# A decoder block's self-attention: the value projection in 128-token split matmuls, its result staged and moved across partitions by DMA

**Profiler page.** The page is one execution under the profiler, slowest core; times in us unless marked ns, Lnnn a source line. Parts: engine busy times, 40 slices in busy tenths (PEclk is TensorE's granted clock), DMA queues, the critical chain, the costliest instruction groups (busy, mean ns, idle before and its releaser), DMA issues. The chain is left out here.

```text
span 886.6 us, 15683 instructions
## 1 busy us (share of the span) xinstructions
PE 811.4 (92%) x4884; PEld 566.3 (64%) x4884; DVE 597.5 (67%) x1388; ACT 455.8 (51%) x927; POOL 361.7 (41%) x300
## 2 busy tenths in 40 slices
PE   3499999999899999899999996799998589999998
PEld 2266566665565665665665556566655468888887
DVE  5579588597397696596795657567684765555554
ACT  4477566486386575475675454154645342323322
POOL 5055555455355455355455565157675130000000
PEclk9799999999899999899999997599999579999999
DMA  4111201202102102002012027300000000000000
GB/s 145 36 43 24 61 15 35 48 19 55 27 20 51 35 20 67 16 19 66 20 25 61 18 54 167 109 0 1 1 1 0 1 0 1 13 0 12 0 12 12
DMA packets 38209, 29.01 MB, mean 33 GB/s; under 512 B 13536, under 2 KB 37344, under 8 KB 38000
## 3 DMA queue, kind: packets, MB, share of 16 engines
q1 hardware_dynamic: 38128, 28.03, 12.4%
HBM read 10.19 MB, written 1.05 MB: 13 GB/s over the span
## 5 line engine op out<-in xcount | busy, mean ns | idle before, releaser
L323 POOL TENSOR_TENSOR p_sum<-p_sum,probs 128x512 f32<-128x512 f32 x128 | 163.8, 1280 | 137.7 <-ACT probs L365 134.4
L426 DVE TENSOR_REDUCE neg_max<-scores 128x1 fp32r<-128x512 f32 x256 | 173.3, 685 | 64.4 <-PE scores L566 63.0
L365 ACT ACTIVATE probs<-scoresT 128x512 f32<-128x512 f32 x256 | 152.6, 597 | 85.1 <-PE scoresT L608 78.1
L584 PE MATMUL out_and_sum<-probs,vals_self 128*64 128x256 f32 x1024 | 140.3, 396 | 0.0
L320 POOL TENSOR_TENSOR p_sum<-probs 128x512 f32<-128x512 f32 x64 | 81.7, 1277 | 126.0 <-ACT probs L365 126.0
L604 PE MATMUL scoresT<-qk 128*128 128x512 f32 x256 | 115.4, 451 | 5.5 <-issue 5.5
L566 PE MATMUL scores<-qk 128*128 128x512 f32 x256 | 103.3, 406 | 8.8 <-DMA qk<-qk 8.4
L608 PE MATMUL scoresT<-q_lo,keys_ones 128*128 128x512 f32 x256 | 103.3, 403 | 8.1 <-ACT q_lo L384 6.5
L584 PEld LDWEIGHTS out_and_sum<-probs,vals_self 128*64 128x64 f32 x1024 | 62.7, 137 | 65.7 <-issue 25.2
L1239 ACT ACTIVATE gate<-g 128x512 f32<-128x512 f32 x72 | 42.9, 597 | 118.1 <-PE u L1360 118.1
L1314 DVE TENSOR_TENSOR hidden<-gate,u 128x512 f32<-128x512 f32 x72 | 49.3, 687 | 76.9 <-ACT gate L1239 76.7
(11 more groups left out here) (204 smaller groups left out, 1446.4 us busy)
## 6 DMA issues: line engine op xcount, KB each, us to landing
qk<-qk SPq DMA_DIRECT2D x128, 64.0 KB, 2.0
keys_ones<-qk SPq DMA_DIRECT2D x128, 64.0 KB, 2.0
ctx_rep<-in_ctxT SPq DMA_DIRECT2D x4, 616.0 KB, 7.6
up<-in_up SPq DMA_DIRECT2D x2, 1024.0 KB, 6.8
x_res<-in_x SPq DMA_DIRECT2D x4, 256.0 KB, 3.5
down<-in_down SPq DMA_DIRECT2D x1, 1024.0 KB, 8.9
out<-x_res SPq DMA_DIRECT2D x4, 256.0 KB, 2.3
attn<-in_wqT SPq DMA_DIRECT2D x1, 512.0 KB, 5.3
```

The source lines that it names most:

```text
L323: pool.tensor_tensor(total, total, probs[:, ml % PB, :], ALU.add)\
L365: act.activation(probs[:, ml % PB, :], st[:, ml % 2, :], ACT.Exp, scale=DH ** -0.5).then_inc(p_ready, 1)
L426: dve.tensor_reduce(neg_max[:, ml // KB % 4, ml % KB * GT:ml % KB * GT + 1], sc[:, ml % 2, :], AX.X, ALU.max, negate=True).then_inc(max_re ...
L584: pe.matmul(ov[DH * odd:DH * odd + DH, gl % 2, 0:HALF], vals[:, gl, b, :], probs[:, (gl * KB + b) % PB, HALF * odd:HALF * odd + HALF], sta ...
```

**Old kernel.**

| | before |
|---|---|
| median of 3 runs | 885.4 us (883.1 to 888.08) |
| profiled execution, its span | 888.41 us, 886.6 us |
| PE busy | 811.4 us, 92% |
| DVE busy | 597.5 us, 67% |
| ACT busy | 455.8 us, 51% |
| POOL busy | 361.7 us, 41% |
| queue q1: packets, MB, share of 16 engines | 38128, 28.03, 12.4% |
| mean granted TensorE clock | 0.948 |

**Task.**

```python
def _L0_attn_ref(x, wq, wk, wv, wo):          # here x is layernorm(x): (4, 512, 128); w*: (1024, 128)
    xq = jnp.einsum('bsh,oh->bso', x, wq)
    xk = jnp.einsum('bsh,oh->bso', x, wk)
    xv = jnp.einsum('bsh,oh->bso', x, wv)
    xq = xq.reshape(bsz, N_HEADS, seqlen, HEAD_DIM)   # 16 heads, 64 features
    ...
    scores = jax.nn.softmax(jnp.einsum('bhid,bhjd->bhij', xq, xk) * SCALE, axis=-1)
    out = jnp.einsum('bhij,bhjd->bhid', scores, xv)
    out = out.reshape(bsz, seqlen, N_HEADS * HEAD_DIM)
    return jnp.einsum('bso,ho->bsh', out, wo)
```

**Patch.** The values of 128 tokens by 512 features are made by three float32r matmuls (high by high, low by high, high by low), with `wv_hi` and `wv_lo` split once at the start by ScalarE and GpSimd. ScalarE copies the result to `staged`, tokens on the partitions. From there the DMA queue sends it to `vals`, four transfers of 32 partitions a group, each partition in four pieces of 256 bytes. The value jobs stand at steps 20, 22, 26 and 28, and GpSimd's sum `x_part` is gone.

```diff
--- before.py
+++ after.py
@@ -124,7 +124,7 @@
 
 PAIRS = C // 2
 JOBS = {1: ("xt", 0), 2: ("wo", 0), **{4 + 2 * i: ("qk", i) for i in range(PAIRS)},
-        20: ("v", 0), 24: ("v", 1), 28: ("v", 2), 31: ("v", 3)}
+        20: ("v", 0), 22: ("v", 1), 26: ("v", 2), 28: ("v", 3)}
 ORDER = list(JOBS.values())
 FIRST_JOBS = [j for j in ORDER if j[0] != "wo"]
 
@@ -164,11 +164,12 @@
     x = t["x"]
     xn = sb("xn_part", [P, PT // P, D], F32)
     xT_hi, xT_lo = sb("xT_hi", [P, PT], F32R), sb("xT_lo", [P, PT], F32R)
-    x_part = sb("x_part", [P, PT], F32)
 
     w_hi = t["wqk_hi"]
     w_lo = t["wqk_lo"]
     wvT, woT = sb("wvT", [P, C * DH], F32), sb("woT", [P, C // 2, D], F32)
+    wv_hi, wv_lo = sb("wv_hi", [P, C * DH], F32R), sb("wv_lo", [P, C * DH], F32R)
+    staged = sb("staged_vals", [P, 2, KB, 4, DH], F32)
     qk = [sb(f"qk{s}", [P, 2, HG, C, GT], F32R) for s in range(2)]
     q_lo = [sb(f"q_lo{s}", [P, HG, C, GT], F32R) for s in range(2)]
     keys_ones = sb("keys_ones", [P, 2, POS], F32R)
@@ -200,7 +201,8 @@
     dve_chain = sem("dve_chain")
     xn_ready, xT_hi_ready, xT_ready = sem("xn_ready"), sem("xT_hi_ready"), sem("xT_ready")
     w_hi_ready, w_ready, w_rest_ready, ones_ready = sem("w_hi_ready"), sem("w_ready"), sem("w_rest_ready"), sem("ones_ready")
-    x_part_ready = sem("x_part_ready")
+    wv_hi_ready, wv_ready = sem("wv_hi_ready"), sem("wv_ready")
+    vals_landed = [sem(f"vals_landed{s}") for s in range(2)]
     job_full, hi_ready, qk_ready = sem("job_full"), sem("hi_ready"), sem("qk_ready")
     v_ready, ident_ready = sem("v_ready"), sem("ident_ready")
     x_added = sem("x_added")
@@ -283,13 +285,30 @@
             sp.wait_ge(ones_ready, 5)
             for g in range(4):
                 double_queries(g)
+            def values_across(g):
+
+                part, gl = g // HG, g % HG
+                rows = slice(gl % 4 * GT, gl % 4 * GT + GT)
+                sp.wait_ge(v_ready, part * 4 + 2 * (gl // 4) + 2)
+                if g >= HG:
+                    sp.wait_ge(ov_full, g - HG + 1)
+                if g >= 2:
+                    sp.wait_ge(vals_landed[g % 2], g // 2 * 64)
+                for j in range(4):
+                    sp.dma_start(vals[j * GT:j * GT + GT, gl], staged[rows, gl // 4, :, j, :]).then_inc(vals_landed[g % 2], 16)
+
             for g in range(PARTS * HG):
                 keys_down(g)
                 ahead = g - g % HG + 2 * ((g + 2) % HG) + (HG if g % HG >= HG - 2 else 0)
-                if (g + 2) % HG < HG // 2:
-                    for q in (ahead, ahead + 1):
-                        if 4 <= q < PARTS * HG:
-                            double_queries(q)
+                for q in (ahead, ahead + 1):
+                    if (g + 2) % HG < HG // 2 and 4 <= q < PARTS * HG:
+                        double_queries(q)
+                if g == 0:
+                    values_across(0)
+                    values_across(1)
+                for v in (ahead - 2, ahead - 1):
+                    if 1 <= (g + 2) % HG <= HG // 2 and 0 <= v < PARTS * HG:
+                        values_across(v)
 
             sp.wait_ge(job_full, jobs_before(PARTS - 1))
             for name in EARLY:
@@ -303,11 +322,6 @@
             pool.memset(keys_ones[:].bitcast(F32), 1.0).then_inc(ones_ready, 1)
             pool.memset(ones[:], 1.0).then_inc(ones_ready, 1)
             pool.memset(neg_max[:].bitcast(F32), 0.0).then_inc(ones_ready, 1)
-
-            def whole_tokens(target):
-                pool.wait_ge(xT_ready, target + 1)
-                pool.tensor_tensor(x_part[:], xT_hi[:].bitcast(F32), xT_lo[:].bitcast(F32), ALU.add)\
-                    .then_inc(x_part_ready, 1)
 
             def sum_probs(m, g, ml):
 
@@ -328,11 +342,10 @@
                     ahead = k + LAG_ST
                     if has_next or ahead < STEPS:
                         sum_probs(part * STEPS + ahead, part * HG + ahead // KB, ahead)
-                    if k == 6 and has_next:
-                        whole_tokens(part + 1)
 
             weights_low(pool, range(2, len(WEIGHT_PIECES)))
-            whole_tokens(0)
+            pool.wait_ge(wv_hi_ready, 1)
+            pool.tensor_tensor(wv_lo[:], wvT[:], wv_hi[:].bitcast(F32), ALU.subtract).then_inc(wv_ready, 1)
             for m in range(LAG_ST):
                 sum_probs(m, m // KB, m)
             for_parts(pool, steps)
@@ -354,8 +367,9 @@
                         last = act.activation(qk[slot][own, :, :, h * PAIRS + i, :], made[own], ACT.Copy)
                     last.then_inc(hi_ready, 1)
                 elif kind == "v":
-                    wait_for(act, ov_full, part * HG + 2 * i + 2 if not isinstance(part, int) or part >= 0 else 0)
-                    act.activation(vals[:, 2 * i:2 * i + 2, :, :], bank.rearrange("p (g b d) -> p g b d", g=2, b=KB),
+                    for landed in vals_landed:
+                        wait_for(act, landed, part * 256 + 128 * (i // 2) + 128)
+                    act.activation(staged[:, i // 2].rearrange("p b j d -> p (b j d)")[:, i % 2 * POS:(i % 2 + 1) * POS], bank,
                                    ACT.Copy).then_inc(v_ready, 1)
 
             def exponentials(m, ml, g):
@@ -391,6 +405,9 @@
             for job in FIRST_JOBS:
                 if job[0] != "v":
                     first(job)
+                if job == ("qk", 0):
+                    act.wait_ge(wv_loaded, 32)
+                    act.activation(wv_hi[:], wvT[:], ACT.Copy).then_inc(wv_hi_ready, 1)
             act.activation(ident_r[:], ident[:], ACT.Copy).then_inc(ident_ready, 1)
             act.wait_ge(ones_ready, 5)
             for kind, i in START:
@@ -539,14 +556,10 @@
                         pe.matmul(out, hi, xT_lo[:], start=False, stop=False)
                         last = pe.matmul(out, lo, xT_hi[:], start=False, stop=True)
                 elif kind == "v":
-                    if i == 0:
-                        pe.wait_ge(x_part_ready, target + 1)
-                    wv = wvT[:].rearrange("p (b j d) -> p b j d", b=KB, j=4)
-                    for e in range(2):
-                        gl = 2 * i + e
-                        for j in range(4):
-                            last = pe.matmul(bank[GT * j:GT * j + GT, e * 256:(e + 1) * 256],
-                                             x_part[:, gl * GT:(gl + 1) * GT], wv[:, :, j, :], start=True, stop=True)
+                    tokens, features = slice(i // 2 * P, i // 2 * P + P), slice(i % 2 * POS, (i % 2 + 1) * POS)
+                    pe.matmul(bank, xT_hi[:, tokens], wv_hi[:, features], start=True, stop=False)
+                    pe.matmul(bank, xT_lo[:, tokens], wv_hi[:, features], start=False, stop=False)
+                    last = pe.matmul(bank, xT_hi[:, tokens], wv_lo[:, features], start=False, stop=True)
                 else:
                     for n in range(PT // P):
                         pe.wait_ge(attn_ready, target * HG + (n + 1) * (P // GT))
@@ -619,8 +632,8 @@
                             pe.wait_ge(qk_ready, (part + 2) * PAIRS)
                         scores(part * STEPS + ahead, ahead, slot if ahead < STEPS else 1 - slot)
                     gl = k // KB
-                    if k % (2 * KB) == 1:
-                        pe.wait_ge(v_ready, part * (HG // 2) + gl // 2 + 1)
+                    if k % KB == 1:
+                        pe.wait_ge(vals_landed[gl % 2], part * 256 + gl // 2 * 64 + 64)
                     if k % 2 == 1:
                         weighted(part * HG + gl, gl, k % KB // 2, has_next)
                     if k % KB == KB - 1:
@@ -640,6 +653,7 @@
             pe.wait_ge(ones_ready, 5)
             pe.wait_ge(ident_ready, 1)
             pe.wait_ge(wv_loaded, 32)
+            pe.wait_ge(wv_ready, 1)
             for kind, i in START:
                 if kind == "s":
                     scores(i, i, 0)
```

**Forecast.** TensorE was taken to set the pace in self-attention, with the one in-order DMA queue already full at part boundaries. 885 + 6 (seven boundaries, net of the saving) + 12 (start) gave about 903 us, expected between 882 and 925 us.

**After the run.** The kernel now needs 7.0% more time.

The changed kernel takes 947.91 us, the median of 4 runs (941.54 to 953.51), against 886.51 us before in the same comparison: a ratio of 1.070, 95% interval 1.064 to 1.077. It is 61 us slower.

A forecast was written before the change was run, and what follows sets the result against it.

The forecast's parts named there:

- The projection gives back 0.50 us a job, 16 us in all: TensorE in self-attention: three wide matmuls cost 0.70 us where eight narrow ones cost 1.20 us, over 32 jobs.
- The transfers queue ahead of the keys and make them late, at the start and at the boundaries: In-order DMA queue: four issues a group, two groups together, hold it 4.7 us between one group's keys and the next.
- At the start a stall of 8.6 us, then 3 us: Kernel start: group 1's keys, used at 49.01 us, land near 57.6 us behind four value groups; next group stalls 3 us.
- Plus 0.8 us for each of seven boundaries, a stall of 2 us and one of 0.8 us against 2.0 us saved: Part boundaries: late keys stall TensorE at two groups, net of each part's saving, some 6 us over seven boundaries.
- Stalls that lower the clock would add to it: TensorE's granted clock: stalls that lower it would add to about 903 us; no size was given.

**Why the direction was right and the size wrong.**

The main cause of the 61 us is the in-order queue of the one engine that issues the transfers. Each value transfer holds it for 0.65 us or more, eight stand together ahead of a group's keys around every part boundary, and TensorE, which had almost no gap, waits 54.6 us for keys where it waited 1.6 us. With the transfers left out the kernel took 871.3 us; with the transfers alone added to the old kernel it took 949.0 us, as much as the whole change. It is the issues and not the bytes: the same bytes in one transfer a group took 879.6 us. The pieces matter little: four transfers a group with pieces of 1 KB instead of 256 bytes still took 939.1 us, in a single run. In these two kernels the values land in other places than the weighting needs, so they give times and no usable kernel. With the transfers as they are, but placed one group at a time in the queue's order, the kernel took 904.0 us.

Point by point:

- *The projection gives back 0.50 us a job, 16 us in all.* Right: a traced job cost 0.51 us less, and without the transfers the kernel was 16.1 us faster than before. That the second number fits so closely is in part luck: that kernel idles once, for 3.6 us, at the end of its loop, where the old one idles twice, for 5.5 us.
- *The transfers queue ahead of the keys and make them late, at the start and at the boundaries.* Right, and shown by the times just given.
- *At the start a stall of 8.6 us, then 3 us.* Right in sum: 9.53 and 1.57 us were traced.
- *Plus 0.8 us for each of seven boundaries, a stall of 2 us and one of 0.8 us against 2.0 us saved.* This step failed. The waits for keys outside the start are 54.6 - 2.49 - 9.53 - 1.57 = 41.0 us, 5.9 us a boundary where 2.8 us were counted, 19.6 us for the seven: the first stall is 2.4 us at the first boundary, as priced, but the second is 3.0 us, and three boundaries have a third. Eight issues took 5.2 to 6.7 us and not 4.7 us, so that keys go out every 10.5 us or more. And the need for the keys was read at the wrong boundary. Near 220 us the old kernel happens to idle, for 2.54 us, at the end of its loop and then runs at a granted clock of 0.50 from 231.7 to 236 us, so that the second group's keys were wanted 10.4 us after the first group's; two of seven boundaries have that idle. At the boundary before it, without one, the first matmuls of two groups that read such keys (L608) are 7.85 us apart, so the queue falls behind TensorE by some 2.7 us a group. In the timeline of TensorE in the old kernel, the boundary without the idle, then the one near 220 us, and last the idle at the other such boundary:

```profile
160.03 0.40 PE L608 MATMUL scoresT<-q_lo,keys_ones 128*128 128x512 f32 x1
...
167.88 0.49 PE L608 MATMUL scoresT<-q_lo,keys_ones 128*128 128x512 f32 x1 [0.80 <-ACT q_lo L384]
```

```profile
221.23 0.40 PE L608 MATMUL scoresT<-q_lo,keys_ones 128*128 128x512 f32 x1
...
229.69 0.49 PE L604 MATMUL scoresT<-qk 128*128 128x512 f32 x1 [2.54 <-issue]
...
231.62 0.79 PE L608 MATMUL scoresT<-q_lo,keys_ones 128*128 128x512 f32 x1 [0.47 <-ACT q_lo L384]
...
357.64 0.79 PE L604 MATMUL scoresT<-qk 128*128 128x512 f32 x1 [2.97 <-issue]
```

- *Stalls that lower the clock would add to it.* Named, but counted as nothing, and this step failed as well. The changed kernel and the one without transfers give TensorE the same matmuls. Their profiled spans differ by 943.2 - 869.9 = 73.3 us, and that splits into more idle time, 123.3 against 77.4 us, and into the same work taking longer, 819.9 against 792.5 us: about 27 us (8 matmul records are missing in the second trace). The old kernel and the old kernel with the transfers alone show the same: 811.4 us of work became 830.8 us. What stretches it is the granted clock, which fell to 0.50 behind 14 of the 20 waits: a stretch of 2.02 us took 3.53 us behind the first wait at a boundary. No run held the clock up while the waits stayed, so the 27 us rest on the traces. By the section "Terms" of the Trainium skill's page "TensorE: Matmul & The Clock Gate", the penalty of the lower clock is about the throttled time times the share of the pulses held back. By that rule the mean clocks give 943.2 x (1 - 0.923) = 73 us and 869.9 x (1 - 0.951) = 43 us; their difference is an estimate of 30 us, and the 27 us of the traces agree with it.

The boundaries come to 41.0 - 19.6 = 21.4 us more than was counted, and the clock to about 27 us; other idle time shrank a little. Together that is nearly all of the 45 us between the forecast of 903 us and the measured 947.9 us.

The Trainium skill's page "DMA: Bandwidth & Descriptors", in "Rules for kernel authors", advises one 128-partition transfer in place of two to disjoint partition halves. The runs agree, here with quarters: 879.6 us against 939.1 us. The Trainium skill's page "Perfetto Trace Analysis", in "What 'DMA-bound' means", says that large descriptors are what matters, also where the issuing sequencer is the limit. Here that holds only in small part: pieces four times as large shortened eight issues from 5.57 to 4.98 us, and the kernel stayed at 939.1 us, while a quarter of the issues brought it to 879.6 us.

**What to carry to other kernels.**

Price a new transfer twice: its landing, and the time for which its issue holds the queue, and then look who stands behind it in program order. Read the slack of those followers at several places of the loop, since one place with an accidental idle looks roomier than the rest. If a layout change needs transfers, few and wide ones hold the queue least, and one group at a time does less harm than two together: 904.0 us against 947.9 us here, still slower than the old kernel. Whether the queue of another engine could take the value transfers was not tried. Where a kernel is paced by late data, cheaper work on the waiting engine can be worth nothing: the old and the new projection took 949.0 and 947.9 us behind the same transfers.

**What the runs showed of the hardware that was not expected.**

- The time of one issue hardly changed with what was moved: with 32 partitions in 256-byte pieces it had a median of 0.602 us, in 1 KB pieces 0.590 us, with 128 partitions in 1 KB pieces 0.540 us; issue to landing was 1.8 to 2.0 us for all of them.
- Added traffic by itself cost little: with one transfer a group the queue moved all the bytes of the values, and the kernel was 8.3 us slower than without them, issues included; waits for keys grew by 5.1 us (7.2 us against 2.1 us).
- A TensorE wait of 2.44 us was followed by 3 us at a granted clock of 0.50; the wait itself still showed 1.00. Over the whole kernel TensorE took about 27 us longer for the same matmuls, beside the 45.9 us that it idled longer.
